# Causal attention without softmax: running sums of keys times values ahead of a tile, scores for a tile's own keys

### What does this kernel compute?

```python
def mlp(x, W1, b1, W2, b2):
    return gelu(x @ W1 + b1) @ W2 + b2

xn = layernorm(x)                                  # x: 8 x 512 x 128
q, k, v = mlp(xn, ..q), mlp(xn, ..k), mlp(xn, ..v)
scores = einsum('bid,bjd->bij', q, k) / scale      # scale = sqrt(128 * 256)
scores = scores * tril(ones(512, 512))             # a causal mask, no softmax
att = einsum('bij,bjd->bid', scores, v)
att = layernorm(att) * ln_w + ln_b
shared = geglu(xn @ Ws1 + bs1) @ Ws2 + bs2
w = top-2 softmax weights of (xn @ Wr + br) / 1.5  # 12 experts
routed = sum over e of w[:, e] * (geglu(xn @ We1[e] + be1[e]) @ We2[e] + be2[e])
out = x + att + shared + routed
```

### What was edited?

For each batch, `diag` stays as it is. `left` and `rest`, and the two copies of their scores by ScalarE, are gone. In their place, `keys` transposes the first three tiles of keys with TensorE (they lie with the width on the partitions; the product needs the tokens there), ScalarE copies them to SBUF, and `states` multiplies each with its values to a 128x128 matrix. VectorE copies the first and adds each further one to the sum before it. `attend` makes one product per tile with the own scores, and for tiles 1 to 3 one more of the queries with the running sum.

```diff
@@ -64,8 +64,8 @@
 
 FRONT = 3
 DIAG_AT = {3: 3, 10: 4, 17: 5}
-LEFT_AT = {j + 1: b for j, b in DIAG_AT.items()}
-REST_AT = {j + 2: b for j, b in DIAG_AT.items()}
+KEYS_AT = {j + 1: b for j, b in DIAG_AT.items()}
+STATES_AT = {j + 2: b for j, b in DIAG_AT.items()}
 ATTEND_AT = {j + 3: b for j, b in DIAG_AT.items()}
 STATS_AT = {j + 4: b for j, b in DIAG_AT.items()}
 SETS = ((0, 1, 2), (3, 4, 5), (6, 7))
@@ -252,11 +252,10 @@
 
             return 2 * (m // 3) + m % 3 + 1
 
-        def block_at(j, i):
-
-            if i == j:
-                return j * P
-            return SEQ + ((i - 1) if j == 0 else 3 if j == 2 else 4 + i - 2) * P
+
+        own_scores = [s_all[:, u, 0:SEQ] for u in range(2)]
+        keys_by_token = [s_all[:, u, SEQ:SEQ + (TPB - 1) * P] for u in range(2)]
+        state = [s_all[:, u, SEQ + (TPB - 1) * P:SEQ + 2 * (TPB - 1) * P] for u in range(2)]
 
         block = ctx.enter_context(nc.Block())
 
@@ -484,15 +483,11 @@
                 nc.scalar.activation(gate_sb[:, c, :], bank[4 + c][:, :], ACT.Gelu,
                                      bias=bcol[:, B_S1 + CS + c:B_S1 + CS + c + 1]).then_inc(d_gate, 1)
 
-            def scores_left(b, at):
-                act.wait_ge(c_l, b + 1)
+            def keys_out(b, at):
+                act.wait_ge(c_k, b + 1)
                 if b >= 2:
-                    act.wait_ge(c_o, b - 1)
-                nc.scalar.activation(s_all[:, b % 2, SEQ:2 * SEQ], bank[at][:, :], ACT.Copy).then_inc(c_left, 1)
-
-            def scores_rest(b, at):
-                act.wait_ge(c_r, b + 1)
-                nc.scalar.activation(s_all[:, b % 2, 2 * SEQ:2 * SEQ + 2 * P], bank[at][:, 0:2 * P], ACT.Copy).then_inc(c_rest, 1)
+                    act.wait_ge(c_s, b - 1)
+                nc.scalar.activation(keys_by_token[b % 2], bank[at][:, 0:(TPB - 1) * P], ACT.Copy).then_inc(c_key, 1)
 
             def attention_out(b, at):
                 act.wait_ge(c_o, b + 1)
@@ -510,14 +505,11 @@
                 for c in range(CS):
                     shared_gate(b, c)
                 if b == BATCH - 2:
-                    scores_left(0, 7)
-            scores_rest(0, 6)
-            scores_left(1, 5)
+                    keys_out(0, 7)
+            keys_out(1, 5)
             attention_out(0, 7)
-            scores_rest(1, 4)
-            scores_left(2, 7)
+            keys_out(2, 7)
             attention_out(1, 5)
-            scores_rest(2, 6)
             attention_out(2, 7)
 
             def weight_high(j):
@@ -559,20 +551,16 @@
                 if j >= 2:
                     weigh_rows(j - 2)
                 expert_gate(j, 2)
-                if j in LEFT_AT:
-                    scores_left(LEFT_AT[j], 3)
-                if j in REST_AT:
-                    scores_rest(REST_AT[j], 3)
+                if j in KEYS_AT:
+                    keys_out(KEYS_AT[j], 3)
                 if j in ATTEND_AT:
                     attention_out(ATTEND_AT[j], 3)
                 if j in NORMAL_AT:
                     attention_normal(NORMAL_AT[j])
             weigh_rows(EXPERT_TILES - 2)
             weigh_rows(EXPERT_TILES - 1)
-            scores_left(6, 5)
-            scores_left(7, 7)
-            scores_rest(6, 4)
-            scores_rest(7, 6)
+            keys_out(6, 5)
+            keys_out(7, 7)
             attention_out(6, 5)
             attention_out(7, 7)
             attention_normal(6)
@@ -750,8 +738,20 @@
                 dve.wait_ge(c_d, b + 1)
                 if b >= 2:
                     dve.wait_ge(c_o, b - 1)
-                nc.vector.tensor_tensor(s_all[:, b % 2, 0:SEQ].rearrange("p (t s) -> p t s", s=P),
+                nc.vector.tensor_tensor(own_scores[b % 2].rearrange("p (t s) -> p t s", s=P),
                                         bank[at][:, :].rearrange("p (t s) -> p t s", s=P), over_tiles(mask), ALU.mult).then_inc(c_mask, 1)
+
+            def states_out(b, at):
+
+                dve.wait_ge(c_s, b + 1)
+                if b >= 2:
+                    dve.wait_ge(c_o, b - 1)
+                to = state[b % 2]
+                nc.vector.tensor_copy(to[:, 0:P], bank[at][:, 0:P]).then_inc(c_sum, 1)
+                dve.wait_ge(c_sum, 2 * b + 1)
+                nc.vector.tensor_tensor(to[:, P:2 * P], bank[at][:, P:2 * P], to[:, 0:P], ALU.add).then_inc(c_sum, 1)
+                dve.wait_ge(c_sum, 2 * b + 2)
+                nc.vector.tensor_tensor(to[:, 2 * P:3 * P], bank[at][:, 2 * P:3 * P], to[:, P:2 * P], ALU.add).then_inc(c_state, 1)
 
             def attention_stats(b):
                 dve.wait_ge(c_out, b + 1)
@@ -840,8 +840,11 @@
                     add_shared(b - 1)
                 if b == BATCH - 2:
                     scores_diag(0, 6)
+            states_out(0, 6)
             scores_diag(1, 4)
+            states_out(1, 4)
             scores_diag(2, 6)
+            states_out(2, 6)
             add_shared(BATCH - 1)
 
             def weight_low(j):
@@ -886,6 +889,8 @@
                 expert_act(j, 2)
                 if j in DIAG_AT:
                     scores_diag(DIAG_AT[j], 3)
+                if j in STATES_AT:
+                    states_out(STATES_AT[j], 3)
                 if j in STATS_AT:
                     attention_stats(STATS_AT[j])
                 if j in MOMENTS_AT:
@@ -912,6 +917,8 @@
 
             scores_diag(6, 4)
             scores_diag(7, 6)
+            states_out(6, 4)
+            states_out(7, 6)
             attention_stats(6)
             attention_stats(7)
             attention_moments(2)
@@ -1060,30 +1067,35 @@
                                   start=(c == 0), stop=(c == CS - 1))
                 last.then_inc(d_y, 1)
 
-            def scores(to, b, j, i, n):
-                return mm(to, kT_all[:, b * SEQ + j * P:b * SEQ + (j + 1) * P], qT_all[:, b * SEQ + i * P:b * SEQ + (i + n) * P],
-                          start=True, stop=True)
+            def tile(ap, b, i):
+                return ap[:, b * SEQ + i * P:b * SEQ + (i + 1) * P]
 
             def diag(b, at):
-                for t in range(TPB):
-                    last = scores(bank[at][:, t * P:(t + 1) * P], b, t, t, 1)
+                for i in range(TPB):
+                    last = mm(bank[at][:, i * P:(i + 1) * P], tile(kT_all, b, i), tile(qT_all, b, i), start=True, stop=True)
                 last.then_inc(c_d, 1)
 
-            def left(b, at):
-                scores(bank[at][:, 0:3 * P], b, 0, 1, 3)
-                scores(bank[at][:, 3 * P:4 * P], b, 2, 3, 1).then_inc(c_l, 1)
-
-            def rest(b, at):
-                scores(bank[at][:, 0:2 * P], b, 1, 2, 2).then_inc(c_r, 1)
+            def keys(b, at):
+                for i in range(TPB - 1):
+                    last = nc.tensor.transpose(bank[at][:, i * P:(i + 1) * P], tile(kT_all, b, i), ident)
+                last.then_inc(c_k, 1)
+
+            def states(b, at):
+                pe.wait_ge(c_key, b + 1)
+                for i in range(TPB - 1):
+                    last = mm(bank[at][:, i * P:(i + 1) * P], keys_by_token[b % 2][:, i * P:(i + 1) * P], v_all[:, b * TPB + i, :],
+                              start=True, stop=True)
+                last.then_inc(c_s, 1)
 
             def attend(b, at):
+
                 pe.wait_ge(c_mask, b + 1)
-                pe.wait_ge(c_left, b + 1)
-                pe.wait_ge(c_rest, b + 1)
+                pe.wait_ge(c_state, b + 1)
                 for i in range(TPB):
-                    for j in range(i + 1):
-                        last = mm(bank[at][:, i * D:(i + 1) * D], s_all[:, b % 2, block_at(j, i):block_at(j, i) + P], v_all[:, b * TPB + j, :],
-                                  start=(j == 0), stop=(j == i))
+                    to = bank[at][:, i * D:(i + 1) * D]
+                    last = mm(to, own_scores[b % 2][:, i * P:(i + 1) * P], v_all[:, b * TPB + i, :], start=True, stop=(i == 0))
+                    if i:
+                        last = mm(to, tile(qT_all, b, i), state[b % 2][:, (i - 1) * P:i * P], start=False, stop=True)
                 last.then_inc(c_o, 1)
 
             pe.wait_ge(ws1_low, 1)
@@ -1096,21 +1108,21 @@
                 if b == BATCH - 2:
                     pe.wait_ge(r_start, 1)
                     diag(0, 6)
-                    left(0, 7)
+                    keys(0, 7)
             pe.wait_ge(c_mask, 1)
-            rest(0, 6)
+            states(0, 6)
             pe.wait_ge(d_gate, CS * BATCH)
             diag(1, 4)
-            left(1, 5)
+            keys(1, 5)
             attend(0, 7)
+            pe.wait_ge(c_mask, 2)
+            states(1, 4)
             diag(2, 6)
-            pe.wait_ge(c_mask, 2)
-            rest(1, 4)
             pe.wait_ge(c_out, 1)
-            left(2, 7)
+            keys(2, 7)
             attend(1, 5)
             pe.wait_ge(c_mask, 3)
-            rest(2, 6)
+            states(2, 6)
             shared_down(BATCH - 1)
             attend(2, 7)
 
@@ -1159,12 +1171,11 @@
                 if j in DIAG_AT:
```

(23 more changed lines are left out.)

### What does the profiler show before the change?

How to read it: one execution, slowest core, us unless ns; L and a number is a source line. 1 busy time by engine, 2 the same in 40 slices (tenths; PEclk the granted TensorE clock), 3 DMA queues, 4 the chain that set the end, 5 groups by cost and what they waited for, 6 DMA issues and landing times.

```text
span 328.3 us, 7019 instructions
## 1 busy us (share of the span) xinstructions
PE 305.3 (93%) x2255; PEld 275.8 (84%) x2255; DVE 229.7 (70%) x660; ACT 204.8 (62%) x455; POOL 168.4 (51%) x171
## 2 busy tenths in 40 slices
PE   8799999999999949999999999999999999999790
PEld 8667776678899939999898989999998999999640
DVE  5988775686453157865985698869988888775266
ACT  3577677633323236776868687868888888785230
POOL 3567867777776000572444344444864446766220
PEclk9989999999999998999999999999999999999996
DMA  7914543114587300565774576758787777841498
GB/s 210 278 36 145 180 149 123 51 51 136 140 241 300 101 0 0 169 211 189 224 230 159 184 227 225 227 158 272 242 239 228 234 231 247 260 160 44 144 385 262
DMA packets 40532, 59.85 MB, mean 182 GB/s; under 512 B 5360, under 2 KB 24432, under 8 KB 40272
## 3 DMA queue, kind: packets, MB, share of 16 engines
q1 hardware_dynamic: 35696, 49.44, 49.3%
q0 software_dynamic: 4800, 9.97, 8.4%
HBM read 45.24 MB, written 15.17 MB: 184 GB/s over the span
## 4 chain that ended last, share of the span: by engine, by line
PE 68%; DVE 12%; ACT 8%; issue 5%; DMA 3%; POOL 2%; SPq 0%; DVEq 0%; ACTq 0%
PE bank L1143 13%; PE bank L934 10%; PE bank L935 9%; PE bank L936 9%; PE bank L1059 4%; PE bank L1000 4%; PE bank L1085 4%; PE bank L1064 4%; DVE xT_lo L849 3%; ACT qT_all L505 3%; PE bank L1120 2%; PE bank L983 2%; DVE wide L860 2%; PE bank L1192 2%; ACT xT_hi L528 2%
## 5 line engine op out<-in xcount | busy, mean ns | idle before, releaser
L373 POOL DMA_INDIRECT result<-h_sb,wide x86 | 87.5, 1017 | 108.1 <-ACT h_sb L545 93.7
L934 PE MATMUL bank<-xT_hi 128*128 128x256 f32 x258 | 84.2, 326 | 7.1 <-DVE xT_lo L854 6.6
L539 ACT ACTIVATE gate_sb<-bank,down 128x256 f32<-128x256 f32 x129 | 61.0, 473 | 30.4 <-PE bank L936 26.1
L1143 PE MATMUL bank<-down,wide 128*128 128x128 f32 x516 | 78.1, 274 | 0.0
L367 POOL DMA_INDIRECT slot_x<-wide,slot x64 | 62.6, 978 | 23.8 <-issue 18.1
L860 DVE SCALAR_TENSOR_TENSOR wide<-bank,down,gate_sb 128x256 f32<-128x256 f32 x129 | 60.6, 478 | 18.2 <-ACT gate_sb L539 17.1
L936 PE MATMUL bank<-xT_hi,xT_lo 128*128 128x256 f32 x258 | 73.2, 284 | 0.0
L935 PE MATMUL bank<-xT_lo,xT_hi 128*128 128x256 f32 x258 | 73.2, 284 | 0.0
L1143 PEld LDWEIGHTS bank<-down,wide 128*128 128x128 f32 x516 | 68.1, 191 | 0.0
L934 PEld LDWEIGHTS bank<-xT_hi 128*128 128x128 f32 x258 | 49.6, 192 | 9.7 <-DVE xT_lo L854 9.7
L849 DVE TENSOR_TENSOR xT_lo<-up,xT_hi 128x768 fp32r<-128x768 f32 x43 | 41.0, 954 | 22.8 <-ACT xT_hi L528 22.7
(11 more groups left out here) (117 smaller groups left out, 486.7 us busy)
## 6 DMA issues: line engine op xcount, KB each, us to landing
up<-in_expert SPq DMA_DIRECT2D x43, 384.0 KB, 3.3
down<-in_expert SPq DMA_DIRECT2D x43, 259.0 KB, 3.6
wide<-slot_x SPq DMA_DIRECT2D x43, 132.0 KB
wide<-result SPq DMA_DIRECT2D x8, 512.0 KB, 7.7
out<-x_all SPq DMA_DIRECT2D x8, 256.0 KB, 3.4
slot_x<-in_pads SPq DMA_DIRECT2D x12, 132.0 KB
x_all<-in_x SPq DMA_DIRECT2D x3, 512.0 KB, 6.1
wide<-wide SPq DMA_DIRECT2D x3, 512.0 KB, 5.3
```

The lines of the kernel that those rows point to most:

```text
L373: nc.gpsimd.indirect_dma_start(result, bass.IndirectOffsetOnAxis(ap=xs_sb[j % ROW_RING][:, s, D:D + 1].bitcast(u32), axis=0), ys_sb[:, j % ...
L539: nc.scalar.activation(egate[:, m % 4, :], bank[UP_BANKS[m % 4]][:, 0:SLOTS], ACT.Gelu, bias=e2_sb[j % WEIGHT_RING][:, CR + c:CR + c + 1]) ...
L934: mm(dst, w_high, x_high, start=True, stop=False)
L1143: last = mm(bank[u][:, s * D:(s + 1) * D], eact[:, u, c, s * P:(s + 1) * P], e2_sb[j % WEIGHT_RING][:, W_DOWN + c * D:W_DOWN + (c + 1) * D ...
```

### How long did it take before?

| | |
|---|---|
| median of 3 runs | 329.38 us (328.98 to 329.83) |
| the profiled execution | 330.08 us, span 328.3 us |
| TensorE, matmul (PE) | 305.3 us busy, 93% |
| TensorE, weight load (PEld) | 275.8 us, 84% |
| VectorE (DVE) | 229.7 us, 70% |
| ScalarE (ACT) | 204.8 us, 62% |
| GpSimd (POOL) | 168.4 us, 51% |
| TensorE's granted clock, mean | 0.982 of full speed |
| scores, L1064 | 112 matmul records, 14 for each batch |
| attend, L1085 | 160 matmul records, 20 for each batch |

### What happened to the run time?

New time over old: 0.9844, so faster.

The changed kernel takes 323.92 us (median of 4 runs, 323.07 to 325.63) against 329.29 us (328.98 to 329.83) before in the same comparison. The ratio is 0.9844, with a 95% interval of 0.9819 to 0.9870: 5.1 us less by the ratio, 5.4 us by the medians.

What follows compares the result with a forecast made beforehand. The prediction took TensorE's work to be the time ahead of and within the expert loop; 2.9 us saved in each, 5.8 less about 0.7, is 5.1 us, giving 324.3 us, with a range of 322.9 to 326.4 us.

Steps and rivals of the forecast that it cites:

- The sum of TensorE's work: Per batch on TensorE: scores, transposes, states and products take 3.45 us instead of 4.42 us, 0.97 us less.
- Ahead of the loop: Batches 0 to 2, TensorE busy all the time: 2.9 us less, with a likely wait of 0 to 0.2 us per batch.
- The guess of 0.27 us for each of VectorE's operations: Three dependent 128x128 VectorE operations added per batch: 0.27 us each, 0.9 us with the gaps.
- The gap of about 5 us: At 116.5 us, a chain through ScalarE and VectorE: it moves earlier and keeps its 5 us length.
- Within the loop: Batches 3 to 5: 2.9 us less; VectorE falls behind in tile 12, for which 0.4 us in all is taken off.
- After the loop: Batches 6 and 7: last scatters and the read of their results set the time until 311.40 us; TensorE's saving brings nothing.
- The total: Whole kernel: 5.8 less about 0.7 is 5.1 us saved, so 324.3 us; chance of faster 0.93.
- The strongest way to the other side: At each attend and tiles after: VectorE waits of 1.2 us per batch instead of 0.1, ending at 330.8 us; slower 0.03.

### Why was the prediction right, and where a term was off?

**The main cause.** The kernel is faster because TensorE has less to do in two stretches where it is busy nearly all the time: ahead of the expert loop (batches 0 to 2) and within it (batches 3 to 5). The new form in batches 0 to 2 alone took 326.85 us against 329.39 us before, 2.5 us less, and in batches 3 to 5 alone 325.63 us, 3.8 us less. In batches 6 and 7 alone it took 330.34 us, 0.95 us more. The three add up to 5.35 us, and the whole change measured 5.4 us by its medians (323.92 us against 329.29 us).

Putting TensorE's work back, by transposing the keys and multiplying keys with values twice, 1.0 us per batch, with nothing else touched, took 330.76 us. Of that the repeated work explains 5.3 us: in the profile the stretch ahead of the loop is 2.7 us longer again, of 2.6 us won, and the loop, less the slow start at a low clock that each execution has, 2.6 us longer, of 3.4 us won. The rest came in the last stretch, which in that profile took 3.4 us more, by a slow write of result rows and a lower clock in the sums. So TensorE's work is 5.3 of the 6.0 us won in the two stretches. About 0.8 us in the loop, by one profile each, is left for ScalarE's missing copies and the new order of the waits, which were not tried by themselves.

**The sum of TensorE's work** was forecast as 3.45 us per batch instead of 4.42 us, from two rows of the chain before the change (2.19 us for all scores of a batch, 2.23 us for their products with the values). The chain after has exactly these terms: own scores 0.89 us, transposes 0.33 us, products of keys and values 0.67 us, and seven products at attend of 0.22 us each. The Trainium skill, page "TensorE: Matmul & The Clock Gate", section "Terms", calls the transpose mode 4 times faster for FP32. By what each adds to the chain, the trace does not agree: a transpose takes 0.11 us and a float32 multiply of the same size 0.22 us, a factor of 2.

**Ahead of the loop** the forecast was 2.9 us, less 0 to 0.2 us of wait for VectorE's sums per batch. The profiles have 22.2 us instead of 24.8 us from the first own scores to the first expert multiply, 2.6 us. The wait is there, 0.14 us each at the attends of batches 0 and 1, and batch 2 has none, since 1.79 us of the shared part lie between. The guess of 0.27 us for each of VectorE's operations was near the 0.29 us measured. The gap of about 5 us that follows moved earlier and kept its length, 4.84 us of idle TensorE in both, as forecast.

**Within the loop** a term had the wrong sign. The prediction took 0.4 us off because VectorE was to fall behind in one loop tile, where the new sums come on top of an addition of attention rows. But TensorE's waits for the split rows were 1.4 us in the loop, against 1.8 us before. With a TensorE load of 2.9 us less, that makes 3.3 us, and 3.3 us is also what the loop became shorter once the slow start of each execution is taken off (172.4 to 172.7 us instead of 175.7 to 176.1 us). VectorE had room: three operations of 0.29 us per batch came two tiles after the own scores, and the running sum is needed only a tile later. What made the waits shrink was not tried. They stayed low, at 1.2 us, when TensorE's work was put back, so it is not TensorE's lighter load. ScalarE, which makes the high part of the split first, had one copy of 0.49 us per batch where it had two of 0.60 and 0.38 us, and VectorE's waits for that high part fell from 19.8 to 12.7 us in the loop.

**After the loop** the forecast was that TensorE's 1.9 us less are worth nothing. They are, since the end hangs on the last scatters and the read of their results. The stretch from the first of those scatters to TensorE's first sum took 12.41 us before and 12.46 us after. What the forecast missed is a side effect: TensorE, done earlier, waits 3.2 us instead of 1.5 us for the result rows, and a lower clock was seen behind such a pause. In one profiled execution with only these batches changed, the granted clock was 0.69 and 0.50 in the first 4 us of the sums, and the rest of the kernel took 18.40 us instead of 16.90 us. In the profiled execution of the full change it stayed at 1.00.

**The total** of 324.3 us, against 323.92 us measured, rests on the right mechanism. That it came so close is in part luck. The loop was forecast to gain 2.5 us and gained 3.3 us at equal clock, so the term taken off there was mis-sized by about 0.8 us (0.4 us off against 0.4 us gained). Against it stood something that the forecast did not have: the slow start of the loop cost 2.7 us in the profiled execution of the changed kernel and 1.7 us in the one before. That cost changes from one execution to the next, 1.6 to 3.0 us over eight profiles, and blurs differences of this size. The strongest way to the other side, new waits of 1.2 us per batch on VectorE's chain, did not come: the largest wait on it was 0.2 us.

**What stays open** is whether the changed kernel as a whole loses time to the longer pause in its last stretch. With batches 6 and 7 left in the old form it took 323.13 us (ratio 0.9827, 0.9802 to 0.9852), and with nine idle multiplies in the pause 324.08 us (0.9852, 0.9831 to 0.9872); the two disagree about it, and both intervals hold the changed kernel's 0.9844.

### What carries over to other kernels?

Where scores are used without a softmax, a sum over all earlier keys can be taken once as keys times values, and each later tile pays one multiply for it; count what that saves in TensorE's records, and count the transposes with it. Then multiply the saving only by the batches that lie where TensorE sets the time: here six of eight. A side chain of small VectorE operations costs little if other work of TensorE's stands between its start and its use: here three operations of 0.29 us cost 0.14 us behind 1.22 us of such work, and nothing behind 1.79 us. Work taken away from TensorE just ahead of a wait for a DMA only makes the pause longer. Behind the longer pause here one profile lost 1.5 us to a lower clock and another lost nothing.

### What did the hardware show that I had not expected?

The pause ahead of the loop is 4.84 or 4.85 us in every profiled execution, and what it costs is not the same. Before the change, the two windows of 2 us behind it had a clock of 0.62 and 0.53; with batches 0 to 2 alone in the new form the clock was 0.50 for 6.0 us. Three kernels do the same work up to the last stretch: the changed one, the one that keeps the old form in batches 6 and 7, and the one with the idle multiplies. They lost 2.66, 2.70 and 1.66 us in the first 8 us of the loop, the last two of them on one chip (for the first and the last, the clock was 0.50, 0.50, 0.67, 1.00 against 0.50, 0.67, 1.00, 1.00). So 1 us of difference arises with no difference in the work, as much as the terms that a forecast of this kind argues about. A pause of 3.2 to 3.6 us in the last stretch was followed by a lower clock in two profiled executions and by the full clock in one.
